# Batch 0's expert blocks between the tail steps of batch 1, and batch 0's own tail four half-steps sooner

## The diff under test

The steps of batch 0's tail stand up to four half-steps sooner, the values of its last head group are taken two at a time so that its context is copied sooner, and fewer mask seeds are made by the vector engine. The blocks and the tail of batch 1 are written out in one order for each engine, in which blocks 0 to 2 and some products of blocks 3 and 4 come ahead of the second feed-forward product. The transposed rows are copied by the scalar engine alone, and six of sixteen roundings of expert weights (high_part) move between the dense experts. On GpSimd the gathers of expert weights come ahead of batch 1's first root and wait for the last transposed scores and no longer for the last values. Cut: renamed semaphores, the bank of the second feed-forward product, and the vector engine's own copy_turned, which goes.

```diff
@@ -69,11 +69,10 @@
 (TURN_CTX0, TURN_CTX1, TURN_BACK, PROJECT, TURN_H, FF1_0, FF1_1, FF1_2, FF1_3, FF2, TURN_H3, ROUTE, TOKENS, RANK,
  TURN_GATES, GATED_BIAS) = STEPS = range(16)
-FINISH_AT = (43, 44, 46, 47, 49, 50, 51, 52, 53, 55, 57, 59, 60, 62, 65, 67)
+FINISH_AT = (39, 40, 42, 43, 45, 46, 47, 48, 49, 51, 53, 55, 56, 60, 62, 64)
 FINISH = {at: step for step, at in enumerate(FINISH_AT)}
-LATE_AT = {0: TURN_H3, 2: ROUTE, 5: TURN_GATES, 7: GATED_BIAS}
-TURN_ROWS_AT = {0: 1, 4: 2, 8: 3}
+ON_VECTOR = (1, 3, 5, 9, 11, 13)
 def width(columns):
...
@@ -286,13 +285,22 @@
         def ff1_bank(b, f):
-            return bank[7] if b and f % 2 else aux[b]
-
-        def ff2_bank(b):
-            return bank[4] if b else aux[b]
+            return bank[4] if b and f % 2 else aux[b]
         def down_bank(i):
             return bank[7] if i % 2 else bank[3]
+
+        def hidden_ready(i):
+
+            on_vector = sum(n <= i for n in ON_VECTOR)
+            return (hid_dve, on_vector) if i in ON_VECTOR else (hid_act, i + 1 - on_vector)
+
+        def chunks_of(s):
+
+            group, k = divmod(s - LAG, QT)
+            if group != NG // B - 1:
+                return group, range(k, k + 1) if s >= LAG else range(0)
+            return group, range(2 * k, 2 * k + 2) if 2 * k < QT else range(0)
         block = ctx.enter_context(nc.Block())
...
@@ -323,7 +331,7 @@
             if j == 2:
-                return unit % 2 == 1 if unit < UNITS // B else 2 * unit >= FINISH_AT[TURN_H]
+                return unit % 2 == 1 if unit < UNITS // B else FINISH_AT[FF1_3] <= 2 * unit < FINISH_AT[TOKENS]
             return j == 0
...
@@ -569,15 +577,16 @@
             for k in range(2):
                 for t in range(QT):
                     scatter_tokens(k, t)
-            finish(1, PROJECT)
             pool.wait_ge(extras_ready, 1)
-            pool.wait_ge(pv_done, QT * NG)
+            pool.wait_ge(tr_done, HG * UNITS)
             for k in range(EXTRA):
                 gather_extra(k)
+            finish(1, PROJECT)
+            rests(0)
             finish(1, FF2)
             finish(1, TURN_H3)
-            for e in range(NE):
+            for e in range(1, NE):
                 rests(e)
             pool.wait_ge(mixed_out, 16 * GROUPS)
             for k in range(2):
...
@@ -717,8 +726,10 @@
                 if not seeded_by_vector(0, j):
                     seed(0, j)
             for s in range(UNITS + LAG + 1):
-                if s % QT == 1 and s >= 2 * QT:
+                if s % QT == 1 and s >= 2 * QT and s // QT - 2 != NG // B - 1:
                     copy_ctx(s // QT - 2)
+                if s == QT * (NG // B) + 3:
+                    copy_ctx(NG // B - 1)
                 for j in range(HG):
                     if j % 2 == 0 and 2 * s + j // 2 - 1 in FINISH:
                         finish(0, FINISH[2 * s + j // 2 - 1])
...
@@ -769,30 +780,60 @@
                 act.wait_ge(route_in, B)
                 act.activation(rounded(h3_parts[:, 0, :]), h3_t[:, tokens(1)], ACT.Copy).then_inc(h3_hi, 1)
-            finish(1, TURN_BACK)
-            for n in range(2):
-                high_part(n)
-            for step in (TURN_H, FF1_0, FF1_1, FF1_2, FF1_3):
-                finish(1, step)
-            copy_turned(0)
-            hidden(0)
-            for i in range(BLOCKS):
-                if i % 2 and i + 1 < BLOCKS:
-                    hidden(i + 1)
-                copy_rows(i)
-                if i in LATE_AT:
-                    if LATE_AT[i] == ROUTE:
-                        high_tokens()
-                    finish(1, LATE_AT[i])
-                if TURN_ROWS_AT.get(i) == 2:
-                    copy_turned(2)
-                if i:
-                    high_part(i + 1)
-            for e in range(NE):
+            def high_hidden(e):
                 for f in range(FT):
                     act.wait_ge(hid_gated, e * FT + f + 1)
                     act.activation(rounded(hid_part(e, 1)[:, f, :]), hid_part(e, 0)[:, f, :], ACT.Relu
                                    ).then_inc(hid_hi_ready, 1)
+
+            finish(1, TURN_BACK)
+            high_part(0)
+            high_part(1)
+            copy_turned(0)
+            hidden(0)
+            copy_turned(1)
+            hidden(2)
+            copy_rows(0)
+            copy_rows(1)
+            for step in (TURN_H, FF1_0, FF1_1, FF1_2, FF1_3):
+                finish(1, step)
+            copy_rows(2)
+            hidden(4)
+            copy_turned(2)
+            copy_rows(3)
+            hidden(6)
+            copy_rows(4)
+            copy_rows(5)
+            finish(1, TURN_H3)
+            hidden(7)
+            copy_rows(6)
+            hidden(8)
+            high_part(2)
+            copy_rows(7)
+            high_tokens()
+            finish(1, ROUTE)
+            copy_turned(3)
+            copy_rows(8)
+            hidden(10)
+            high_part(3)
+            high_part(4)
+            copy_rows(9)
+            high_part(5)
+            copy_rows(10)
+            hidden(12)
+            high_part(6)
+            copy_rows(11)
+            high_part(7)
+            high_part(8)
+            hidden(14)
+            copy_rows(12)
+            high_part(9)
+            copy_rows(13)
+            copy_rows(14)
+            for e in range(NE):
+                high_hidden(e)
+                for n in range(10 + 2 * e, min(12 + 2 * e, 2 * NE)):
+                    high_part(n)
             act.wait_ge(down_done_e, NE)
             act.activation(y_t[:, :], bank[6][:, :], ACT.Copy).then_inc(y_copied, 1)
...
@@ -941,15 +982,14 @@
                     f = step - FF1_0
                     pe.wait_ge(affine_done[b], 2)
                     wait(pe, ff_half, FT * b + f - b)
-                    if b and f == 1:
-                        pe.wait_ge(base_added, 1)
                     pe.matmul(ff1_bank(b, f)[:, :], L["w1"][:, f * P:(f + 1) * P], h_t[:, :], start=True, stop=True
                               ).then_inc(ff1_done, 1)
                 if step == FF2:
+                    wait(pe, ff_half, (FT * b + 3) * b)
                     for f in range(FT):
                         pe.wait_ge(ff_ready, FT * b + f + 1)
                         for t in range(QT):
-                            last = pe.matmul(ff2_bank(b)[:, t * P:(t + 1) * P], ff_a[:, f, t * P:(t + 1) * P],
+                            last = pe.matmul(aux[b][:, t * P:(t + 1) * P], ff_a[:, f, t * P:(t + 1) * P],
                                              L["w2"][:, f * P:(f + 1) * P], start=(f == 0 and t == 0),
                                              stop=(f == FT - 1), skip_group_check=True)
                     last.then_inc(ff2_done, 1)
...
@@ -1009,8 +1049,10 @@
                     if 1 <= s <= UNITS:
                         turn_scores(s - 1, j)
                         turn_scores(s - 1, j + 1)
-                    if j == 2 and s >= LAG:
-                        values((s - LAG) // QT, (s - LAG) % QT)
+                    if j == 2:
+                        group, chunks = chunks_of(s)
+                        for k in chunks:
+                            values(group, k)
                     if 2 * s + j // 2 in FINISH:
                         finish(0, FINISH[2 * s + j // 2])
...
@@ -1019,22 +1061,21 @@
                 pe.wait_ge(rows_in[g], 16)
                 if g == 0:
                     pe.wait_ge(ctx_copied, NG)
-                else:
-                    pe.wait_ge((x_copied_act, x_copied_dve)[(g - 1) % 2], (g - 1) // 2 + 1)
+                wait(pe, x_copied, g)
                 for n, i in enumerate(range(QT * g, min(QT * g + QT, BLOCKS))):
                     last = pe.transpose(bank[6][:, n * P:(n + 1) * P], xs[:, i, :], ident)
                 last.then_inc(rows_turned, 1)
             def up_block(i):
-                g = i // QT
-                pe.wait_ge((x_copied_act, x_copied_dve)[g % 2], g // 2 + 1)
+                pe.wait_ge(x_copied, i // QT + 1)
                 if i < NE:
                     pe.wait_ge(experts_in[i], 16)
                 else:
                     pe.wait_ge(extra_in[i - NE], 16)
-                wait(pe, hid_act if i % 2 else hid_dve, (i - 1) // 2)
+                if i >= 3:
+                    pe.wait_ge(*hidden_ready(i - 3))
                 up_w = expert_weights(i)[0]
                 for f in range(FT):
                     last = pe.matmul(bank[i % 3][:, f * P:(f + 1) * P], up_w[:, f * P:(f + 1) * P],
...
@@ -1043,7 +1084,9 @@
             def down_block(i):
-                pe.wait_ge(hid_dve if i % 2 else hid_act, i // 2 + 1)
+                pe.wait_ge(*hidden_ready(i))
+                if i == 1:
+                    pe.wait_ge(base_added, 1)
                 wait(pe, ys_ready, i - 1)
                 down_w = expert_weights(i)[1]
...
@@ -1075,24 +1118,55 @@
                                    hid_part(e, 2)[:, f, :], e == 0 and f == 0, e == NE - 1 and f == FT - 1)
                 last.then_inc(down_done_e, 1)
```

(101 more changed lines are left out.)

## The program it belongs to

```python
x = adapter(x, domain)            # down 128->32, gelu, expert matrix, up, residual, layer norm
x = rotate(x, theta, phi)
# one transformer layer on (2, 512, 128), 16 heads of width 8, a 512x512 bias for each head
x = layer(x, mask, timestep, attention_bias, ...)   # attention, W_o, feed-forward 128->512->128, norms
# mixture of experts, 8 experts, the 2 best of each token
h = layernorm(x) * ln_g + ln_b
m_t = h.mean(1, keepdims=True); v_t = h.var(1, keepdims=True)     # over the tokens
h = (h - m_t) * rsqrt(v_t + 1e-08) * gamma + beta                 # style of the subject
probs = softmax(h @ router_w)
gates, idx = top_k(probs, 2); gates = gates / gates.sum(-1, keepdims=True)
hid = relu(einsum('nd,edf->nef', h, exp_w1) + exp_b1)
eout = einsum('nef,efd->ned', hid, exp_w2) + exp_b2
out = x + einsum('ned,ne->nd', eout, combine)
```

## The kernel as it stood

| what | value |
|---|---|
| median of 3 runs | 340.98 us |
| the profiled execution | 341.05 us, its span 339.3 us |
| TensorE busy | 280.3 us, 83% |
| VectorE busy | 249.1 us, 73% |
| ScalarE busy | 193.0 us, 57% |
| GpSimd busy | 160.7 us, 47% |
| chain that ended last | PE 43%, DVE 33%, issue 10%, POOL 6%, DMA 4%, ACT 3% |
| mean granted TensorE clock | 0.889 of full speed |

### Profiler output for the unedited kernel

How to read it: one execution, slowest core, us unless ns; L and a number is a source line. 1 busy time by engine, 2 the same in 40 slices (tenths; PEclk the granted TensorE clock), 3 DMA queues, 4 the chain that set the end, 5 groups by cost and what they waited for, 6 DMA issues and landing times.

```text
span 339.3 us, 5208 instructions
## 1 busy us (share of the span) xinstructions
PE 280.3 (83%) x1695; PEld 188.7 (56%) x1695; DVE 249.1 (73%) x700; ACT 193.0 (57%) x382; POOL 160.7 (47%) x231
## 2 busy tenths in 40 slices
PE   3975558899999999997997759873984889999994
PEld 0552324655455555763455536362584889888873
DVE  3688868999989888668787895124366753799993
ACT  0711377899899999576783653210540637553551
POOL 4756006677667677346342543704414446881000
PEclk9855775899999999998799996967896999999999
DMA  5993548899987989873330000793900117210101
GB/s 203 348 387 139 192 159 298 269 376 275 349 283 298 291 302 299 327 247 124 127 124 3 0 0 2 277 351 113 338 31 0 33 35 230 88 41 8 31 2 31
DMA packets 36694, 59.62 MB, mean 176 GB/s; under 512 B 2219, under 2 KB 14484, under 8 KB 36668
## 3 DMA queue, kind: packets, MB, share of 16 engines
q1 hardware_dynamic: 34812, 54.47, 47.8%
q0 software_dynamic: 1520, 4.73, 4.2%
q10 hardware_dynamic: 336, 0.09, 0.1%
HBM read 52.06 MB, written 7.23 MB: 175 GB/s over the span
## 4 chain that ended last, share of the span: by engine, by line
PE 43%; DVE 33%; issue 10%; POOL 6%; DMA 4%; ACT 3%; SPq 1%; DVEq 0%; POOLq 0%; ACTq 0%
PE bank L893 13%; DVE ring L1266 6%; PE bank L904 6%; DVE hid L1496 6%; DVE hid L1504 4%; PE bank L883 4%; PE bank L946 3%; PE bank L1051 3%; DVE zn L1168 3%; PE bank L1040 3%; POOL sorted_rows L536 2%; DVE bank L1257 2%; PE bank L952 2%; DVE stats L1153 2%; POOL probs L508 2%
## 5 line engine op out<-in xcount | busy, mean ns | idle before, releaser
L522 POOL TENSOR_SCALAR ring<-ring,row_max 128x512 f32<-128x512 f32 x128 | 87.4, 694 | 75.7 <-DVE row_max L1266 75.6
L1266 DVE CUSTOM_DVE_ANT_0 ring<-bank,ring 128x512 f32<-128x512 f32 x128 | 82.9, 686 | 14.9 <-PE bank L883 14.4
L672 ACT ACTIVATE probs<-bank 128x512 f32<-128x512 f32 x128 | 71.4, 597 | 22.1 <-PE bank L893 21.6
L893 PE MATMUL bank<-early,ring 128*128 128x128 f32 x512 | 76.2, 293 | 6.0 <-ACT probs L672 4.7
L893 PEld LDWEIGHTS bank<-early,ring 128*128 128x128 f32 x512 | 58.4, 148 | 26.6 <-issue 14.1
L660 ACT ACTIVATE bank<-mask 128x512 f32<-128x512 uint8 x81 | 48.9, 606 | 14.6 <-DVE row_max L1266 13.9
L904 PE MATMUL bank<-probs,v_st 128*32 128x512 f32 x256 | 34.7, 621 | 0.3 <-ACT ctx_t L681 0.3
L1257 DVE TENSOR_SCALAR bank<-mask 128x512 f32<-128x512 uint8 x47 | 32.4, 689 | 0.0
L794 ACT ACTIVATE hid<-hid 128x512 fp32r<-128x512 f32 x32 | 20.1, 632 | 20.1 <-DVE hid L1496 19.5
L883 PE MATMUL bank<-qk_st 64*128 64x512 bf16 x128 | 27.4, 414 | 4.6 <-DMA qk_st<-k_parts 3.8
L555 POOL TENSOR_TENSOR w_rest<-w_own,w_hi 128x512 fp32r<-128x512 f32 x16 | 20.3, 1270 | 18.1 <-ACT w_hi L766 18.0
(11 more groups left out here) (242 smaller groups left out, 487.4 us busy)
## 6 DMA issues: line engine op xcount, KB each, us to landing
ring<-in_bias SPq DMA_DIRECT2D x32, 1024.0 KB, 8.1
w_own<-in_experts SPq DMA_DIRECT2D x8, 512.0 KB, 7.8
qk_st<-q_parts SPq DMA_DIRECT2D x16, 128.0 KB
qk_st<-k_parts SPq DMA_DIRECT2D x16, 128.0 KB
qk_st<-gate_rows SPq DMA_DIRECT2D x8, 256.0 KB, 5.5
q_parts<-probs SPq DMA_DIRECT2D x4, 384.0 KB, 3.4
k_parts<-probs SPq DMA_DIRECT2D x4, 384.0 KB, 4.1
late<-in_late SPq DMA_DIRECT2D x1, 1020.0 KB, 7.4
```

What stands on the lines that cost most here:

```text
L522: pool.tensor_scalar(ring[:, slot, j, :], ring[:, slot, j, :], -1.0, row_max[:, n:n + 1], ALU.mult, ALU.add).then_inc(shift_done, 1)
L672: act.activation(probs[:, group % 2, j, :, qt * P:(qt + 1) * P], turned_ps[j % 2][:, :].rearrange("p (k q) -> p k q", k=QT), ACT.Exp, scal ...
L893: last = pe.transpose(turned_ps[j % 2][:, k * P:(k + 1) * P], ring[:, unit % RING, j, k * P:(k + 1) * P], ident)
L1266: dve.tensor_tensor_reduce(ring[:, slot, j, :], score_ps[j][:, :], ring[:, slot, j, :], 1.0, -3.0e38, ALU.add, ALU.max, row_max[:, n:n + 1 ...
```

## Measured

The kernel now needs 1.8% more time.

The changed kernel took 346.63 us (median of 4 runs, 344.19 to 350.34) where the kernel before took 340.28 us. The ratio is 1.0183, with an interval of 1.0137 to 1.0228: 1.8% slower.

A forecast was written before the change was run, and what follows sets the result against it. Bound: the vector engine in batch 1's dense experts at the end, before that one chain of batch 1's tail and batch 0's blocks. Sum: 341 - 3 - 8 + 9 = 339; forecast 338 us since more gaps may fill, range 331 to 345.

The forecast's parts named there:

- 8 us won by the blocks: Before the second feed-forward product and in later gaps: expert products fill 8 of 10 us of TensorE's waits (4.76, 5.27 us).
- The scoring loop was to end 3 us sooner: Scoring loop: two half-steps before batch 0's ranking and four mask seeds off the vector engine bring its end some 3 us forward.
- The sorted rows were to land in time: Before the second feed-forward product: sorted rows must have landed, sharing queues with gathered experts, so 8 of 10 us counted.
- the strongest way to the other side: Sorted rows land late; batch 1's chain waits behind block 0 on TensorE; some 5 us won against 9 us stall: 345 us.
- The stall of the vector engine before it adds the mixed rows: Dense stage: mixed-row gathers start near 307 and end near 320 us, so the vector engine stops for about 9 us.

## Looking back

### Why the prediction was wrong

The changed kernel is 1.8% slower because it opens two waits that are worth more than its new order of expert blocks and tail steps saves. The gathers of the mixed rows come too late and stop the vector engine for 11.3 us in the dense stage, and the sorted rows come too late and stop TensorE for 7.9 us ahead of the first block. The forecast was 338 us with 331 to 345 us as the range, and the time was 346.63 us. The step that failed is the one that counted 8 us won by the blocks with the sorted rows there in time; the rows came late, and 2.2 us were won.

**The scoring loop was to end 3 us sooner.** No such gain is shown. The wait of the vector engine for the ranking went from 2.12 to 1.86 us only. The first scatter of batch 0's tokens on GpSimd, which follows the last scores, came at 209.22 us against 210.45 us, but three more kernels with the new loop had it at 207.26, 207.49 and 210.75 us, and the old loop had it at 206.10 us in another kernel. Of the 1.2 us between the kernel before and the changed one, 1.0 us stands already at the middle of the loop, up to which the two do the same. From the 64th of GpSimd's 128 scalings of scores to the last it took 95.9 and 92.7 us with the old loop and 95.7, 95.9, 93.4 and 94.6 us with the new one. So no gain shows beyond what separates two executions.

**Eight products of the expert blocks, moved ahead of the second feed-forward product, and more of them behind it were to fill 8 of the 10 us of two waits of TensorE.** The size was about right where the rows were in time, the mechanism only in part. With the gathers of expert weights put back behind batch 1's first root alone, both waits are gone, and the stretch from the first scatter to the dense stage took 65.6 us and not 77.6 us as in the kernel before. Of the 12.0 us, 8.6 us are idle time of TensorE. The first wait, 4.76 us for the first normalisation, is filled by products of the blocks, as forecast. The second, 5.27 us, was not filled but taken away. It was for a copy of turned rows, which the vector engine made behind the style coefficients at 258.59 us; the changed kernel turns these rows earlier and has the scalar engine copy them. In exchange a later wait, for the gates of batch 1's experts, grew from 0.89 to 3.64 us. The other 3.4 us are busy time: much the same products ran at a mean granted clock of 0.92 and not 0.87, and the forecast had no term for that. What each part of the change is worth here was not separated, except that moving the six roundings alone did not shorten the stretch (79.5 us).

**The sorted rows were to land in time.** This is the step that failed. On GpSimd the gathers of seven blocks' expert weights had been moved ahead of batch 1's first root, and so beside the reads of the sorted rows. The forecast took 2 us off for the shared queues and named late rows that hold TensorE in program order, with 345 us, only as the strongest way to the other side. That is what happened. The four reads of the sorted rows, 960 KB in all, landed some 14.9 us after their issue where they had taken 4.4 us, while 3.67 MB of gathered weights moved in the same 14 us. Of the 12.0 us, 9.8 us were lost to it in the profiled executions (75.4 against 65.6 us): 7.8 us as idle time of TensorE, which waited 7.92 us for the first rows, and 2.0 us as busy time at the lower clock behind it. Over whole kernels it is 6.5 to 6.8 us, by medians and ratios; the profiled execution of the changed kernel, at 350.34 us, lies 3.7 us above its median. With the gathers put back behind the root of batch 1 alone, the kernel took 339.80 us. The Trainium skill has this in DMA: Bandwidth & Descriptors, section Issuing engines are not separate DMA queues: transfers of the sync and the GpSimd engine run on the same 16 DMA engines and interleave. The trace agrees: over these 14 us the GpSimd queue had 66.2% of the engines' time and the sync engine's queue 37.2%, together all of it.

**The stall of the vector engine before it adds the mixed rows was to be about 9 us.** It was 11.27 us, and the dense stage grew by 12.7 us, from 51.2 to 63.9 us: the other 1.4 us are 1.1 us that the first four subtractions of the vector engine took longer and 0.9 us at the end of the span, less 0.6 us at the start of the stage. The cause of the stall is as forecast, its size was set too low. Roundings 14 and 15 stood behind the third expert's group, GpSimd subtracted them before it gathered, and the gathers ended at 317.51 us. Two terms were short: the last two subtractions took 3.48 us and not 2.69 us, and the last gather ended 1.6 us before its rows could be used (317.51 and 319.12 us). With the vector engine's addition of these rows moved from behind expert 3 to behind expert 6 alone, the kernel took 334.35 us; with only the six roundings moved in the kernel before, it took 353.80 us, with the same wait of 11.3 us.

**The sum.** By the profiled executions it is 12.0 us won by the blocks, 9.8 us lost to the late rows, 12.7 us lost in the dense stage and 1.2 us won at the first scatter, which is chance as said above: 9.3 us lost, and the spans differ by 9.2 us (348.5 against 339.3 us). The medians differ by 6.4 us. Against the forecast's own terms the blocks are 5.8 us short (2.2 and not 8), the dense stage is 3.7 us dearer (12.7 and not 9), and the loop is 1.8 us short (1.2 and not 3). With the gathers of weights back behind the root and the addition behind expert 6, the kernel took 327.84 us against 339.51 us: the change without its two costs wins 11.7 us, with a ratio of 0.967 (0.9605 to 0.9736).

### What to carry to other kernels

When work moves behind a later stage because its own engine has room there, follow its result to the end of the chain: here two roundings of 0.57 us each on an engine with idle time delayed eight gathers of a third engine, and the engine that bounds the stage waited 11.3 us for them. Look for the consumer with slack: moving the consumer by three experts took the stall away, and the stage was back at 51.7 us, against 51.2 us in the kernel before. And when transfers are moved forward, list what else is in flight at that time and who waits for it in program order: weights that were first multiplied at 263.35 us, 27 us behind the first rows, delayed rows that were needed at once.

### What the runs showed of the hardware that was not expected

Busy time of each engine, granted clock of TensorE (PEclk) and DMA share in three stretches of the changed kernel, around the stall of the vector engine (307 to 319 us):

```profile
core 0: us, PE busy (x) PEld busy (x) DVE busy (x) ACT busy (x) POOL busy (x), PEclk, DMA share, GB/s
...
307.00:315.00 8.00, 3.22 (x15) 2.33 (x13) 0.85 (x2) 0.00 (x0) 6.48 (x6) 0.90 0.15 41
315.00:322.00 7.00, 0.00 (x0) 0.00 (x0) 2.84 (x9) 0.00 (x0) 1.90 (x3) 0.50 0.10 28
322.00:330.00 8.00, 7.75 (x24) 6.24 (x25) 8.00 (x14) 5.05 (x8) 0.00 (x0) 0.68 0.11 33
```

While TensorE stood idle, its granted clock went to 0.50 of full speed, which is the 1.2 GHz level, and it was 0.68 on average in the stretch after. In the kernel before it was 1.00 from 300 to 330 us. From the last expert's subtractions on the vector engine to the end of the span it took 9.4 us in each of the three kernels with this stall, and 8.5 us in the kernel before and in the two without the stall. That the clock is the cause of these 0.9 us was not tested apart. The slow clock also made TensorE's wait for the sorted rows, 7.92 us, dearer: the first 16 products behind it took 3.78 us at a granted clock of 0.50, and 2.05 us at 0.98 where the rows were in time.

GpSimd and the vector engine slow each other where their operations overlap. In the kernel before, the three operations that make the style coefficients, each of one column, took 1.21, 1.19 and 1.19 us on the vector engine while GpSimd subtracted three weight parts (254.38 us, 3.70 us); in the changed kernel GpSimd was idle there and each took 0.16 us. By these figures some 3.1 us of the wait of 5.27 us in the kernel before came from this, which is an estimate. In the changed kernel three such subtractions (271.42 us, 3.71 us) fall on the choice of batch 1's experts instead: three operations of 32 columns took 1.28, 0.96 and 1.19 us there, where their like took 0.19 to 0.20 us, some 2.9 us more, and TensorE waits 3.65 us for the gates behind them. In the dense stage the vector engine's fourth subtraction took 1.78 us, where the others took 0.68 us, and the two of GpSimd beside it took 1.61 and 1.74 us, where one takes 1.28 us otherwise. Beside the next two groups the vector engine lost nothing (2.48 us for four), and GpSimd's first subtraction took 2.23 us each time. No run moved the subtractions of GpSimd alone. The Trainium skill names it in GPSIMD Engine Reference, section Specifications: GpSimd shares its memory interfaces with the vector engine and contends with its instructions of two SBUF inputs, and the slowed operations named here read two such tiles.
